# Expert results scattered to token order block by block, in a two-layer attention and expert kernel

**Trace summary.** How to read it: one execution, slowest core, us unless ns; L and a number is a source line. 1 busy time by engine, 2 the same in 40 slices (tenths; PEclk the granted TensorE clock), 3 DMA queues, 4 the chain that set the end, 5 groups by cost and what they waited for, 6 DMA issues and landing times.

```text
span 550.8 us, 7753 instructions
## 1 busy us (share of the span) xinstructions
PE 479.8 (87%) x2575; PEld 328.6 (60%) x2575; DVE 397.0 (72%) x785; ACT 261.3 (47%) x512; POOL 87.0 (16%) x78
## 2 busy tenths in 40 slices
PE   3799688999999999898999999999999888984393
PEld 1355354345544544435888888887888688873262
DVE  5878579989997999783874788477657773312497
ACT  4203467777876885853462625353344165510000
POOL 5000211011101112000100025004200500067200
PEclk9799799999999999988999999999999899997598
DMA  7200002399500000021132202111101248633122
GB/s 258 59 2 0 1 1 77 106 334 319 198 0 1 0 2 1 0 77 49 42 74 76 79 0 77 38 40 38 40 0 39 77 127 256 194 96 108 48 76 79
DMA packets 23567, 42.54 MB, mean 77 GB/s; under 512 B 7906, under 2 KB 18274, under 8 KB 23266
## 3 DMA queue, kind: packets, MB, share of 16 engines
q1 hardware_dynamic: 21218, 35.68, 20.4%
q0 software_dynamic: 2304, 6.29, 3.6%
HBM read 32.65 MB, written 21.89 MB: 99 GB/s over the span
## 4 chain that ended last, share of the span: by engine, by line
PE 41%; DVE 7%; issue 2%; ACT 1%; another core or an unknown queue 1%; DMA 1%; DVEq 0%; ACTq 0%
PE psG L1597 6%; PE psG L1598 5%; PE psG L1599 5%; PE psS L1597 5%; PE psS L1599 4%; PE psS L1598 4%; PE psO L1597 2%; PE psO L1599 2%; PE psO L1598 2%; DVE y L2045 1%; DVE y L2048 1%; DVE attT L1893 1%; PE psM L1597 1%; PE psM L1599 1%; PE psM L1598 1%
## 5 line engine op out<-in xcount | busy, mean ns | idle before, releaser
L654 ACT ACTIVATE Pr<-psS 128x512 f32<-128x512 f32 x128 | 69.7, 600 | 39.6 <-PE psS L515 39.1
L725 DVE TENSOR_REDUCE few_Qa<-psG 128x2 fp32r<-128x512 f32 x116 | 74.6, 684 | 11.9 <-PE psG L500 11.9
L733 DVE SCALAR_TENSOR_TENSOR Pr<-Pr,few_W 128x1024 f32<-128x1024 f32 x64 | 79.1, 1242 | 2.8 <-ACT Pr L654 2.6
L498 PE MATMUL psG<-few_KG,QG 128*128 128x512 f32 x116 | 54.4, 513 | 3.2 <-DVE few_Qa L725 3.1
L515 PE MATMUL psS<-few_QAT,few_KP 128*128 128x512 f32 x128 | 49.3, 458 | 4.0 <-ACT Pr L654 2.4
L1832 DVE TENSOR_TENSOR hT_lo<-V,hT_hi 128x512 fp32r<-128x512 f32 x64 | 44.6, 697 | 2.2
L500 PE MATMUL psG<-Mneg,few_identb 128*128 128x512 bf16 x116 | 45.7, 394 | 0.0
L368 POOL TENSOR_TENSOR few_Qa<-Qn,few_Qa 128x256 fp32r<-128x256 f32 x16 | 18.4, 1150 | 170.7 <-ACT few_Qa L599 170.7
L1830 DVE CAST hT_hi<-V 128x512 fp32r<-128x512 f32 x64 | 27.8, 434 | 22.1 <-ACT V L1771 13.3
L515 PEld LDWEIGHTS psS<-few_QAT,few_KP 128*128 128x128 f32 x128 | 21.0, 191 | 29.9 <-issue 25.9
L528 PE MATMUL psO<-Pr,few_VA 128*17 128x512 f32 x256 | 34.6, 615 | 0.0
(11 more groups left out here) (309 smaller groups left out, 1193.2 us busy)
## 6 DMA issues: line engine op xcount, KB each, us to landing
expert_rows<-zeros_dram SPq DMA_DIRECT2D x8, 1536.0 KB, 24.1
block_rows<-expert_rows SPq DMA_DIRECT2D x31, 128.0 KB, 3.1
expert_results<-block_out SPq DMA_DIRECT2D x15, 256.0 KB, 3.1
Pr<-xT_dram SPq DMA_DIRECT2D x2, 1024.0 KB, 8.6
staged<-w_dram SPq DMA_DIRECT2D x4, 512.0 KB, 4.4
x1T<-xT_dram SPq DMA_DIRECT2D x4, 512.0 KB, 4.1
staged<-ew_dram SPq DMA_DIRECT2D x4, 512.0 KB, 3.7
out_dram<-attT SPq DMA_DIRECT2D x12, 128.0 KB, 1.7
```

Of the source, the lines that this page charges most:

```text
L498: nc.tensor.matmul(o, QG[:, (u // 2) % 2, st * P:st * P + P], self.KG[:, u % 2, 2 * p:2 * p + 2, :], start=True, stop=False)
L654: nc.scalar.activation(Pr[:, i % JOBS, 512 * f:512 * f + 512], psS[:, f, :], ACT.Exp, scale=SCALE).then_inc(self.s["s_exp"], 1)
L725: nc.vector.tensor_reduce(self.Qa[:, f % SLOTS, st, 2 * p:2 * p + 2, 48], self.guard_bank(i)[0][:, p, :].rearrange("p (h t) -> p h t", h=2 ...
L733: nc.vector.scalar_tensor_tensor(pr, pr, FMAX, self.W[:, r, :], ALU.min, ALU.mult).then_inc(self.s["s_prob"], 1)
```

**Starting point.**

| what | us |
|---|---|
| time, median of 3 runs (range) | 550.24 (549.83 to 551.38) |
| the profiled execution, its span | 552.61, 550.8 |
| busy PE, DVE, ACT, POOL | 479.8, 397.0, 261.3, 87.0 |
| stretch 400 to 420: PE, DVE busy of 20 | 19.88, 12.32 |
| stretch 460 to 480: PE, DVE busy of 20 | 18.20, 7.64 |
| stretch 500 to 520: PE, DVE, POOL busy of 20 | 2.99, 4.11, 10.49 |
| router of chunk 2 on DVE (L1950 to L2004) | 419.63 to 424.48 |
| scatters of chunk 2's rows on POOL (L1806) | 429.71 to 439.53 |
| one tile of experts on DVE (L2040 to L2048) | 518.28 to 522.92 |
| one mix operation on DVE (L1893) | 0.48 |
| last operation on DVE ends | 548.08 |

**Computes.**

```python
def _L1_ffn_ref(hidden_states, router_w, expert_weights):   # hidden_states: c, the output of _L1_cond_ref
    x = hidden_states.reshape(-1, H)
    probs = jax.nn.softmax(x @ router_w.T, axis=-1)
    topk_vals, topk_idx = jax.lax.top_k(probs, K_TOP)               # K_TOP = 2 of E = 8
    topk_w = topk_vals / (topk_vals.sum(-1, keepdims=True) + 1e-06)
    expert_out = jnp.einsum('nh,eho->eno', x, expert_weights)       # each expert 256 x 256
    combined = jnp.take_along_axis(expert_out.transpose(1, 0, 2), topk_idx[:, :, None], axis=1)
    remap_bias = jnp.take_along_axis(probs, topk_idx, axis=1).T[:, :, None]
    out = ((combined.transpose(1, 0, 2) + remap_bias) * topk_w.T[:, :, None]).sum(axis=0)
...
x = x + _L0_ffn_ref(_L0_cond_ref(x, ...), ...)     # sparse attention, then a ReLU layer
x = x + _L1_ffn_ref(_L1_cond_ref(x, ...), ...)     # GELU layer with an expert per batch (c), then the above
```

**Patch.** Each row of c that is written to `expert_rows` now carries two more elements: the row of `expert_results` where its result belongs, and its share. The places that hold no token are filled beforehand with row numbers of a spare region. ScalarE scales each block by the share as it leaves PSUM, and GpSimd scatters each block's 128 rows to token order as soon as it is there. Three chunks then come back in six plain loads, and are added in six operations of 128 x 1024. The last c stands in front of the blocks, the last router after the fifth turned block, and the first tile of experts among the blocks. Deeper rings, no `place_out`, the results' `back` buffer after the blocks' buffers, and two shorter clears of attention tiles come along.

```diff
-BLOCK_AHEAD, LOAD_AHEAD, ROW_RING, SPLIT_RING, OUT_PAIRS, REGS = 3, 5, 6, 4, 3, 8
+BLOCK_AHEAD, LOAD_AHEAD, ROW_RING, SPLIT_RING, OUT_RING, REGS = 5, 8, 16, 6, 7, 8
+ROW = D + 2
+BLANK = NE * ROOM + (NE - 1) * P
+EXPERTS_AT = (9, 13, 17, 21, 25)
...
-                nc.gpsimd.memset(self.Qa[:, :, :, :, :].bitcast(F32), 0.0).then_inc(self.s["cleared"], 1)
-                nc.gpsimd.memset(self.Ka[:, :, :, :, :].bitcast(F32), 0.0).then_inc(self.s["cleared"], 1)
+                nc.gpsimd.memset(self.Qa[:, :, :, :, 48:AUG].bitcast(F32), 0.0).then_inc(self.s["cleared"], 1)
+                nc.gpsimd.memset(self.Ka[:, :, :, :, 48:AUG].bitcast(F32), 0.0).then_inc(self.s["cleared"], 1)
...
                     yield from jobs_of("gelu", c, range(KW), "act")
+                    yield from jobs_of("c", c, range(KD), "act")
                     if c == SORTED:
                         for i in range(BLOCKS + BLOCK_AHEAD):
                             if i < BLOCKS:
                                 yield from jobs_of("turned", c, range(i, i + 1), "dve")
+                            if i == BLOCK_AHEAD - 1:
+                                yield from jobs_of("router", c, range(1), "dve")
                             if i >= BLOCK_AHEAD:
                                 yield from jobs_of("sorted", c, range(i - BLOCK_AHEAD, i - BLOCK_AHEAD + 1), "act")
-                    yield from jobs_of("c", c, range(KD), "act")
+                            if i - BLOCK_AHEAD in EXPERTS_AT:
+                                j = EXPERTS_AT.index(i - BLOCK_AHEAD)
+                                yield from jobs_of("experts", c, range(j, j + 1), "dve")
                 else:
-                    for t in range(TT):
+                    for t in range(len(EXPERTS_AT) // 5, TT):
                         yield from jobs_of("experts", c - 1, range(5 * t, 5 * t + 5), "dve")
-                        for i in range(SORTED * t, SORTED * (t + 1)):
-                            yield "mix", i // TT, i, "", 0
+                        if t == 1:
+                            yield "bring", SORTED, 0, "", 0
+                        if t == TT - 2:
+                            yield "mix", 0, 0, "", 0
+                    for i in range(1, SORTED):
+                        yield "mix", i, 0, "", 0
...
                 if stage == "sorted":
-                    pair = i // 2
-                    if pair >= OUT_PAIRS and i % 2 == 0:
-                        act.wait_ge(out_sem[pair % OUT_PAIRS], 16 * (pair // OUT_PAIRS))
-                    nc.scalar.copy(block_out[:, pair % OUT_PAIRS, i % 2, :], ps[:, 0:D]).then_inc(d["a_out"], 1)
+                    if i >= OUT_RING:
+                        act.wait_ge(out_sem[(i - OUT_RING) % ROW_RING], 16 * ((i - OUT_RING) // ROW_RING + 1))
+                    act.wait_ge(rows_sem[i % ROW_RING], 16 * (i // ROW_RING + 1))
+                    nc.scalar.activation(block_out[:, i % OUT_RING, :], ps[:, 0:D], ACT.Copy,
+                                         scale=block_rows[:, i % ROW_RING, D + 1:D + 2]).then_inc(d["a_out"], 1)
...
-                for t in range(TT):
-                    for k in range(2):
+                for k in range(2):
+                    if c or k:
+                        pool.wait_ge(d["scattered"], 16 * TT * (2 * c + k))
+                    nc.gpsimd.tensor_copy(crow[:, :, D].bitcast(U32), result_row[:, c, k, :]).then_inc(d["tailed"], 1)
+                    nc.gpsimd.tensor_copy(crow[:, :, D + 1], share[:, c, k, :]).then_inc(d["tailed"], 1)
+                    pool.wait_ge(d["tailed"], 2 * (2 * c + k + 1))
+                    for t in range(TT):
                         nc.gpsimd.indirect_dma_start(
                             room[:, :], bass.IndirectOffsetOnAxis(ap=place_in[:, c, k, t:t + 1], axis=0),
                             crow[:, t, :], None).then_inc(d["scattered"], 16)
-            pool.wait_ge(d["placed_out"], 1)
-            for i in range(OUT_PAIRS):
-                pool.wait_ge(out_sem[i], 16 * len(range(i, (BLOCKS + 1) // 2, OUT_PAIRS)))
-            for i in range(SORTED * TT):
-                for k in range(2):
-                    nc.gpsimd.indirect_dma_start(
-                        returned(2 * i + k), None, made[:, :],
-                        bass.IndirectOffsetOnAxis(ap=place_out[:, i // TT, k, i % TT:i % TT + 1], axis=0)).then_inc(back_sem[i // SORTED], 16)
+            for i in range(BLOCKS):
+                pool.wait_ge(rows_sem[i % ROW_RING], 16 * (i // ROW_RING + 1))
+                pool.wait_ge(d["a_out"], number["sorted", SORTED, i] + 1)
+                nc.gpsimd.indirect_dma_start(
+                    made[:, :], bass.IndirectOffsetOnAxis(ap=block_rows[:, i % ROW_RING, D:D + 1].bitcast(U32), axis=0),
+                    block_out[:, i % OUT_RING, :], None).then_inc(out_sem[i % ROW_RING], 16)
...
-                    o = kept(c, i % TT)
+                    o = attT[:, :, c * QC:(c + 1) * QC]
                     for k in range(2):
-                        settle()
-                        ins = nc.vector.scalar_tensor_tensor(o, returned(2 * i + k), share[:, c, k, i % TT:i % TT + 1], o,
-                                                             ALU.mult, ALU.add)
+                        ins = nc.vector.tensor_tensor(o, o, back[:, c, k, :].rearrange("p (a n) -> p a n", a=KD), ALU.add)
...
-                if stage == "sorted" and (i % 2 or i == BLOCKS - 1):
...
+                if stage == "bring":
+                    for j in range(ROW_RING):
+                        sp.wait_ge(out_sem[j], 16 * len(range(j, BLOCKS, ROW_RING)))
+                    sp.wait_ge(d["a_out"], number["sorted", c, BLOCKS - 1] + 1)
+                    for j in range(SORTED):
+                        for m in range(2):
+                            a = m * ROOM + j * QC
+                            sp.dma_start(back[:, j, m, :].rearrange("p (t e) -> p t e", e=D),
+                                         made[a:a + QC, :].rearrange("(t p) e -> p t e", p=P)).then_inc(back_sem[j], 16)
                 if stage == "mix":
-                    sp.wait_ge(d["mixed"], i + 1)
-                    sp.dma_start(out[i * P:i * P + P, :], kept(c, i % TT)).then_inc(d["stored_mixed"], 16)
+                    sp.wait_ge(d["mixed"], c + 1)
+                    for a in range(KD):
+                        t0 = c * QC + a * 2 * P
+                        sp.dma_start(out[t0:t0 + 2 * P, :].rearrange("(t p) e -> p t e", p=P),
+                                     attT[:, a, c * QC:(c + 1) * QC].rearrange("p (t e) -> p t e", e=D)).then_inc(d["stored_mixed"], 16)
```

More of the change, by code:

```diff
@@ L1411, in bass_adaln_ffn @@
         block_no = y[:, 1, 144:144 + BLOCKS]
-        either_expert = y[:, 1, 192:208].bitcast(BF16)
-        crow = sb("crow", [P, TT_, D], F32)
+        result_row = y[:, 1, 176:176 + SORTED * 2 * TT_].rearrange("p (c k t) -> p c k t", k=2, t=TT_)
+        either_expert = y[:, 1, 208:224].bitcast(BF16)
+        crow = sb("crow", [P, TT_, ROW], F32)
         held = sb("held", [P, SORTED * TT_ + 1, NE], F32)
@@ L1416, in bass_adaln_ffn @@
         place_in = sb("place_in", [P, SORTED, 2, TT_], U32)
-        place_out = sb("place_out", [P, SORTED, 2, TT_], U32)
         share = sb("share", [P, SORTED, 2, TT_], F32)
@@ L1426, in bass_adaln_ffn @@
             first_layers_end = nc.sbuf_base
[L1428 to L1431, removed]
+        with ExitStack() as blocks:
+            block_rows = sb("block_rows", [P, ROW_RING, ROW], F32, blocks)
+            blockT = Split("blockT", [SPLIT_RING, KD, P], blocks)
+            block_out = sb("block_out", [P, OUT_RING, D], F32, blocks)
+        back = sb("back", [P, SORTED, 2, TT_ * D], F32)
+        sb("rest", [P, (first_layers_end - nc.sbuf_base) // 4], F32)
         staged = sb("staged", [P, 2, 1024], F32)
@@ L1437, in kept @@
             return attT[:, t // 2, a:a + D]
-        def returned(j):
-            n = back.shape[1]
-            return back[:, j, :] if j < n else staged[:, (j - n) // 4, (j - n) % 4 * D:((j - n) % 4 + 1) * D]
         tables = [attT[:, k, SORTED * QC:(SORTED + 1) * QC] for k in range(KD)]
@@ L1455, in bass_adaln_ffn @@
         rows_of, blocks_of, blocks_before, blocks_to = table(NE), table(NE), table(NE), table(NE)
-        expert_of, before_of, first_row, left, moved = table(BLOCKS), table(BLOCKS), table(BLOCKS), table(BLOCKS), table(NE)
+        expert_of, before_of, first_row, left = table(BLOCKS), table(BLOCKS), table(BLOCKS), table(BLOCKS)
         over = table(NE * (ROOM // P)).rearrange("p (e j) -> p e j", e=NE)
@@ L1527, in bass_adaln_ffn @@
             "rt_exp", "rt_sub", "rw_ready", "self_dense", "stored0", "stored1",
-            "ld_order", "cleared_rows", "picked", "placed", "scattered", "blocks_known", "placed_out", "block_hi", "mixed",
+            "ld_order", "cleared_rows", "picked", "placed", "tailed", "scattered", "blocks_known", "block_hi", "mixed",
             "stored_mixed", "shared", "pw_added")}
```

(78 more changed lines are left out.)

**After the run.** Faster: a run takes 3.4% less time than it did.

The kernel now takes 531.99 us (median of 4 runs, 531.34 to 533.79) where the kernel before took 550.75 us beside it (4 runs, 549.83 to 551.38). The ratio is 0.9664, with a 95% interval of 0.9636 to 0.9692: 18.8 us faster. The profiled execution took 531.34 us, with a span of 529.4.

What follows compares the result with a forecast made beforehand. GpSimd's 31 scatters were to pace the blocks, landing near 504.5 us; loads by about 517, plus 5 of mixing and about 3.5 of stores, gave 525 to 526. Predicted 526 us, range 515 to 538.

Steps and rivals of the forecast that it cites:

- the router's stall hung on the gathers: Last router on VectorE: 20.6 us under the gathers against 4.9 before; removing them removes about 16 us.
- c only moves: Before the blocks: c's 11.2 us only move ahead of blocks whose rows wait there anyway; first block out at 462.5.
- the change acts on the last 110 us alone: Whole kernel: the forecast placed the change's effect on the last 110 us, with blocks from 449.27 us.
- the scatters run without gaps: Blocks' stretch: 31 scatters on GpSimd, 39 us, longer than the blocks' 32 us, so GpSimd paces the blocks.
- The pace: GpSimd among the blocks: each scatter priced at 1.26 us, like the gathers.
- a sign against stalls: Earlier scatters of rows (429.71 to 439.53) ran beside an unstalled VectorE, speaking against scatters that stall the blocks.
- The prediction's strongest case for a slower kernel: Blocks: scatters stall VectorE's steps or drain at 2.1 us each, 65 us from 462.5, ending near 552; slower 0.05.
- the last scatter: End of the blocks: last scatter issued near 502 us, landed near 504.5.
- the sum behind the blocks: Tail: rows back by about 517, then 5 us of mixing and about 3.5 of stores, giving 525 to 526 us.
- a mixing operation: Tail on VectorE: six operations of an estimated 1.25 us (7.5 us) replace 24 of 0.48 us (11.5 us).
- the first chunk's load: Tail: plain loads bring rows back, estimated at 5 us for the first chunk and 12 us for all three.
- the last stores: Kernel's end: about 3.5 us for the last stores, after the mixing.

**Why the kernel got faster, where part of the gain went, and where the prediction was right and wrong.**

The prediction was 526 us (515 to 538), faster. The kernel took 531.99 us against 550.75. Direction and range held; the middle was 6 us off, because several misses of up to 10 us partly cancelled.

**The main cause.** The end of the program no longer has 24 gathers with a stalled router under them and 24 small additions behind them. By the timed runs this part is worth about 12.8 us: 18.8 us in all, less 4.1 us that the shorter clears give alone and 1.9 us that a shift of addresses gives alone, if they add up. From the end of the last GELU to the end of the span, the profiled execution took 104.2 us before and 93.55 us after, 10.65 us less; the two executions lie 21.4 us apart, more than the timed runs, as the one of the kernel before was slower (552.61 us) than these. The 12.8 us are a subtraction; this part was not run by itself. Two shares of it are measured: with no tile of experts among the blocks the kernel took 535.4 us, so that tile gives 3.4 us, and the additions of the results take VectorE 7.4 us where they took 11.4. What was run is the rival: with c and the router moved ahead of the blocks and the gathers kept, the kernel took 550.05 us, no gain. So the order is not enough; the gain came only with the gathers gone.

**Right: the router's stall hung on the gathers.** Under them it took 20.6 us, and now takes 4.9 us (450.62 to 455.48). With the gathers kept and the router moved away, waits of 3.5 and 9.5 us fell on the expert tiles instead, and the second lifted 4.1 us after the last gather's end, as the router's had lifted 4.0 us after it before.

**Right: c only moves.** The prediction had the first block leave ScalarE at 449.3 + 11.2 + 2 = 462.5 us. It left at 452.63, and 462.5 less the 9.7 us by which the last chunk's first GELU came earlier is 452.8. That it fits to 0.2 us is in part luck: the last GELU ended 10.75 us earlier (435.85 for 446.60), as from 434 to 437 us TensorE's granted clock was 0.50 in the kernel before, and c and the router then took 0.9 us more than the sum has.

**Wrong: that the change acts on the last 110 us alone.** The prediction counted nothing for the two shorter clears, or for the memory that moves. With the clears alone the kernel took 546.15 us against 550.5. In the kernel before, one comparison of VectorE took 5.53 us, from 8.94 to 14.47, while two clears of GpSimd ran from 8.94 to 14.20; with the clears cut, none took more than 1.05 us. The Trainium skill ("SBUF — State Buffer", section "SBUF: two separate sides") has GpSimd share a pair of ports with VectorE, when VectorE's operation runs in a two-port mode, as an exclusive lock, which the one that starts first holds for its whole instruction while the other fully blocks. The trace agrees as to the block, with 5.53 us against a median of 0.48; that the comparison runs in such a mode, no run here shows. With only the first layer's weights 64 bytes lower the kernel took 548.5 us: the ReLU rows that wait for six products each came 1.36 us apart instead of 1.40. Why is open.

**Wrong: that the scatters run without gaps.** The pace was sized well, 1.27 us for an estimated 1.26. But the row of 31 was to take 39 us and took 49.4 (453.88 to 503.27). After every four to eight scatters GpSimd runs out of blocks: ScalarE stands for 2 to 5 us, released in four waits (9.9 us) by nobody that the profile names, and VectorE waits with it. TensorE works through most of it (busy 3.09 of 3.88 us from 475.71 to 479.59), but even it stops, with 15 buffers for 1.13 us, between two products of one accumulation, where the program has no wait. With the scatters replaced by plain stores of the same blocks the kernel took 520.22 us, 11.8 less, and these waits were gone: TensorE was busy 36.52 of 37 us, against 44.30 of 52 with scatters. With 15 buffers for finished blocks in place of 7 it took 533.63 us, gaps and all; with no expert tile among the blocks 535.4 us, gaps and all. So neither a full ring nor the tile makes them. They come with indirect DMAs issued in a row, like the router's old stall, but not with every row: beside eight scatters of chunk 2 in the kernel before (429.71 to 439.53) VectorE was busy 7.94 of 9.82 us, which the prediction took as a sign against stalls. This is where part of the expected gain was lost; what exactly holds the engines was not found. The prediction's strongest case for a slower kernel, scatters that stall the blocks at twice the pace for 65 us, was right in kind and too large: 31 scatters took about a quarter longer than their own pace (48.4 against 38.1 us from first to last start).

**Two misses that cancelled.** The blocks began 9.9 us earlier than predicted and their scatters took about 10 us longer, so the last scatter was issued at 502.30 us, where the prediction had 502. That agreement is luck.

**Wrong: the sum behind the blocks.** It counted the first tile of experts among the blocks and the second and third behind them, but not the fourth. That tile takes 4.7 us (516.40 to 521.07) between the first chunk's mixing and the others', on the engine that sets the end. VectorE ended at 525.95 us, where the prediction had 522. The other terms fit: a mixing operation took 1.24 us (predicted 1.25), the first chunk's load 5.6 us (5), the last stores 3.4 us (3.5). The loads were to start when the last scatter had landed, at 504.5. It did land then (504.5 to 504.7), but they started at 508.42: in SyncE's list the store of the second tile stands ahead of them, and that tile was ready at 507.45. The trace bounds this: VectorE waited 1.71 us for the first rows and for none later. Last, the prediction read the end of the span as the time; the measured time lies 1.9 us above the span (531.34 and 529.4).

**How a scatter is read.** A scatter shows as 0.97 us, but the first record of its rows' landing comes 2.2 us or more after its issue for each of the 31. The 4.1 us that the profile prints beside the scatters rest on one of them alone. The Trainium skill ("Perfetto Trace Analysis", section "DMA Instruction — SWDGE (GPSIMD)") says that the end which the profiler reports for such a DMA is the end of writing its descriptors, not of moving the data. The trace agrees, with 0.97 against at least 2.2 us.

**What to carry to other kernels.**

Count an indirect DMA of GpSimd not only by GpSimd's own time: in rows, here at 1.27 us each, it can also hold up the other engines. Own pace and hold-ups together cost 11.8 us for 31 of them against plain stores, and with the gathers kept, moving the work that stood under them only moved the stall. Read the whole diff for clears and addresses, as two clears longer than needed, beside VectorE's first operations, cost 4.1 us here. In the sum of a tail, list every job on the engine that sets the end, and put loads whose data it waits for ahead of stores that wait for something else in an in-order queue.

**What the hardware showed that was not expected.**

- While GpSimd issues indirect DMAs in a row, all three compute engines can stop with no release that the profile names: ScalarE for up to 3.98 us and TensorE for up to 1.13 us beside scatters, VectorE for 9.50 us beside gathers. The gathers' last stall ended 4.0 and 4.1 us after the last gather in two kernels. In three of the five gaps of the scatters ScalarE went on within 0.1 us of the first landing record of the row's last scatter (469.69, 479.59 and 489.49 against 469.65, 479.65 and 489.42).
- The stall under the gathers outlasts their transfers. In the kernel before, the last packet ends at 515.3 us and the stall lifts at 517.85; with only c and the router moved, at 529.4 and 532.00. For the stretch from 516 to 517 of the kernel before the profile has:

```profile
DMA packets 0, 0.00 MB, mean 0 GB/s; under 512 B 0, under 2 KB 0, under 8 KB 0
```

- Two rivals stay open in part. Loads of instructions: with only c and the router moved, the trace has no packet of an instruction queue between 518 and 532 us, while VectorE stood for 9.50 us. Lost records: the trace holds all 16 landing records for only five of the 31 scatters, each the last of its row, and one to seven for the others. So a releaser can be missing from it, and whether the recording itself takes part was not tested.
- Weights, and the buffers behind them, 64 bytes lower in a partition made six products of TensorE 0.04 us shorter (1.40 to 1.36), and the whole kernel 1.9 us.
